# Cross-attention: the mask added by TensorE, softmax on VectorE from PSUM in halves

**Trace summary.** One profiled execution on the slowest core, in us unless ns is written; L12 is line 12 of the kernel. 1 busy time (PEld: TensorE's weight loads), 2 busy tenths in 40 slices (PEclk: granted clock), 3 DMA queues, 4 the chain that ended last, 5 costly groups with the idle time before them and its releaser, 6 DMA issues. The chain is left out here.

```text
span 518.3 us, 12724 instructions; the slowest of 8 cores (513.1 to 518.3 us)
## 1 busy us (share of the span) xinstructions
PE 478.3 (92%) x4671; PEld 405.5 (78%) x4671; DVE 454.2 (88%) x1591; ACT 347.4 (67%) x607; POOL 223.3 (43%) x266
## 2 busy tenths in 40 slices
PE   7979999999999999999999997794799999589997
PEld 5548788888888888888879976492797899489986
DVE  4767989999999999998989779999999999999970
ACT  1546888888888888888655562339846952973830
POOL 4068877777777777773443000100710440081010
PEclk9999999999999999999999887698599899969999
DMA  8333222222222222238199000000000000000000
GB/s 216 89 80 62 45 44 48 46 45 49 46 47 48 47 47 47 38 71 296 71 330 363 3 2 0 2 3 0 3 2 1 13 2 2 0 13 2 1 13 10
DMA packets 12682, 29.11 MB, mean 56 GB/s; under 512 B 4044, under 2 KB 6348, under 8 KB 11980
## 3 DMA queue, kind: packets, MB, share of 16 engines
q1 hardware_dynamic: 12620, 28.30, 20.6%
HBM read 18.72 MB, written 1.05 MB: 38 GB/s over the span
## 5 line engine op out<-in xcount | busy, mean ns | idle before, releaser
L316 PE MATMUL g_ps<-g_trig_r,b_uv 128*128 128x512 f32 x384 | 112.5, 401 | 0.0
L545 DVE CUSTOM_DVE_ANT_0 b_sx<-g_ps,b_odd 128x512 f32<-128x512 f32 x128 | 83.0, 686 | 14.8 <-ACT b_odd L445 13.5
L578 DVE TENSOR_TENSOR b_pT<-g_ps,b_pT 128x512 f16<-128x512 f32 x128 | 81.6, 679 | 0.8 <-ACT b_pT L456 0.8
L456 ACT CAST b_pT<-g_ps 128x512 f16<-128x512 f32 x128 | 68.8, 589 | 19.2 <-PE g_ps L327 19.1
L316 PEld LDWEIGHTS g_ps<-g_trig_r,b_uv 128*128 128x128 f32 x384 | 67.6, 188 | 11.0
L449 ACT ACTIVATE b_probs<-b_sx,b_nmax 128x1024 f32<-128x1024 f32 x64 | 74.2, 1160 | 1.1 <-DVE b_nmax L549 1.0
L327 PE MATMUL g_ps<-g_ident,b_probs 128*128 128x128 f32 x512 | 68.6, 277 | 0.4 <-DVE b_pT L578 0.3
L2054 POOL TENSOR_TENSOR g_bench<-g_room,g_bench 128x512 f32<-128x512 f32 x24 | 30.9, 1323 | 84.0 <-ACT g_bench L1893 84.0
L1752 PE MATMUL f_ps_h<-g_xrT,g_dn 128*128 128x128 f32 x512 | 60.6, 280 | 1.2 <-ACT g_room L1880 1.1
L1752 PEld LDWEIGHTS f_ps_h<-g_xrT,g_dn 128*128 128x128 f32 x512 | 59.4, 196 | 2.3 <-ACT g_room L1880 1.8
L327 PEld LDWEIGHTS g_ps<-g_ident,b_probs 128*128 128x128 f32 x512 | 54.9, 140 | 1.9 <-ACT b_probs L449 1.7
(11 more groups left out here) (240 smaller groups left out, 929.0 us busy)
## 6 DMA issues: line engine op xcount, KB each, us to landing
g_ks<-g_room SPq DMA_DIRECT2D x64, 64.0 KB, 2.4
g_dn<-in_f_dnT_dram SPq DMA_DIRECT2D x1, 4096.0 KB, 18.5
g_up<-in_f_up_dram SPq DMA_DIRECT2D x1, 4096.0 KB, 29.3
g_qv<-g_km SPq DMA_DIRECT2D x64, 32.0 KB
g_bench<-in_f_wqT_dram SPq DMA_DIRECT2D x1, 2048.0 KB, 8.9
g_room<-in_cross_dram SPq DMA_DIRECT2D x1, 2005.0 KB, 8.4
a_x<-in_x_dram SPq DMA_DIRECT2D x4, 256.0 KB, 6.4
g_qu<-g_xrT SPq DMA_DIRECT2D x32, 32.0 KB, 2.0
```

What stands on the lines that cost most here:

```text
L316: nc.tensor.matmul(ps_s[:, s % 2, w, :], uv[:, u, pu, w, q], trig_r[:, pt, w, :], start=(n == 0), stop=False)
L456: nc.scalar.copy(pT[:, s % RING, 0, 4 * g:4 * g + 4, :], ps_t[:, g, :].rearrange("p (j n) -> p j n", j=4)).then_inc(hi_done, 1)
L545: nc.vector.tensor_tensor_reduce(out=sx[:, s % 2, n * PAIRS:(n + 1) * PAIRS], in0=ps_s[:, s % 2, 0, :], in1=odd[:, s % 2, :], scale=SCALE, ...
L578: nc.vector.tensor_tensor(pT[:, s % RING, 1, keys_of, :], ps_t[:, g, :].rearrange("p (j n) -> p j n", j=4), pT[:, s % RING, 0, keys_of, :] ...
```

**Starting point.**

| | us |
|---|---|
| three timed runs | 519.58, 550.36 (median), 578.64 |
| profiled execution, its own time | 520.04 |
| its span, slowest core | 518.3 (cores: 513.1 to 518.3) |
| PE / PEld busy | 478.3 / 405.5 |
| DVE busy | 454.2 |
| ACT / POOL busy | 347.4 / 223.3 |
| cross-attention stage | about 257 to 325 |

**Task.**

```python
q = _ln(q, qn_w, qn_b) * scale
k = _ln(k, kn_w, kn_b)
attn = jnp.einsum('bihd,bjhd->bhij', q, k)
attn = jnp.where(padding_mask[:, None, None, :], attn, -jnp.inf)
p = jax.nn.softmax(attn, axis=-1)
ctx = jnp.einsum('bhij,bjhd->bihd', p, v).reshape(b, s1, c)
out = ctx @ Wo.T + bo
```

**Patch.** The bias becomes one bf16 row in SBUF, built by GpSimd. A matmul of one contraction row (ones times the bias row, repeated for the four heads) opens each bank's accumulation. VectorE takes maximum and difference from PSUM, each in two halves of eight heads, and the difference writes the scores to SBUF. The next tile's scores wait for the difference of the half that held their banks. One conversion instruction and the semaphore `sc_used` go.

```diff
-        nc.vector.tensor_scalar(self.mask_bias[:, 0, :], self.mask8[:, :], 1.0, 1e30, ALU.subtract, ALU.mult).then_inc(self.mask_ready, 1)
+
+    def mask(self, pool):
+        nc = self.nc
+        nc.gpsimd.memset(self.mask_ones[:, :], 1.0).then_inc(self.mask_ready, 1)
+        nc.gpsimd.tensor_scalar(self.mask_row[:, 0, :], self.mask8[:, :], 1.0, 1e30, ALU.subtract, ALU.mult).then_inc(self.mask_ready, 1)
...
-            def masked(i, groups):
-                u = i % 2
-                dve.wait_ge(keys.mask_ready, 1)
-                dve.wait_ge(sc_ready, i + 1)
+            def half_of(i, half):
+
+                return ps_s[:, 2 * half:2 * half + 2, 0:G * S2].rearrange("p g (h s) -> p g h s", s=S2)
+
+            def by_group(v):
+                return v.rearrange("p (g h) -> p g h", h=G)
+
+            def maxima(i, halves):
+                for half in halves:
+                    dve.wait_ge(sc_ready, 2 * i + half + 1)
+                    nc.vector.tensor_reduce(by_group(pm[:, i % 2, half * HC:(half + 1) * HC]), half_of(i, half), AX_X, ALU.max).then_inc(sm_max, 1)
+
+            def subtract(i):
                 if i >= 2:
 
                     dve.wait_ge(pT_ready, (i - 1) * NG)
-                for g in groups:
-                    last = nc.vector.tensor_tensor(sc[:, u, g * G:(g + 1) * G, :],
-                                                   ps_s[:, g, 0:G * S2].rearrange("p (h s) -> p h s", s=S2),
-                                                   bias[:, 0:1, :].to_broadcast([P, G, S2]), ALU.add)
-                if NG - 1 in groups:
-                    last.then_inc(sc_used, 1)
-
-            def softmax(i, groups=range(NG)):
-                u = i % 2
-                masked(i, groups)
-                dve.wait_ge(sc_used, i + 1)
-                nc.vector.tensor_reduce(pm[:, u, :], sc[:, u, :, :], AX_X, ALU.max).then_inc(sm_max, 1)
-                dve.wait_ge(sm_max, i + 1)
-                nc.vector.tensor_tensor(sc[:, u, :, :], sc[:, u, :, :], bc(pm[:, u, :], H, S2), ALU.subtract).then_inc(sub_ready, 1)
+                for half in range(2):
+                    heads = slice(half * HC, (half + 1) * HC)
+                    dve.wait_ge(sm_max, 2 * i + half + 1)
+                    nc.vector.tensor_tensor(sc[:, i % 2, heads, :].rearrange("p (g h) s -> p g h s", h=G), half_of(i, half),
+                                            by_group(pm[:, i % 2, heads]).unsqueeze(3).to_broadcast([P, 2, G, S2]),
+                                            ALU.subtract).then_inc(sub_ready, 1)
+
+            def softmax(i):
+                maxima(i, range(2))
+                subtract(i)
 
             def context(i):
                 u = i % 2
...
             softmax(2)
             context(0)
             copy_cT(0)
-            masked(3, range(2))
+            maxima(3, range(1))
             result(0)
             norm_result(0)
-            softmax(3, range(2, NG))
+            maxima(3, range(1, 2))
+            subtract(3)
             context(1)
 
             dve.wait_ge(sim_copied, 1)
...
 
             def exp(i):
                 u = i % 2
-                act.wait_ge(sub_ready, i + 1)
+                act.wait_ge(sub_ready, 2 * (i + 1))
                 nc.scalar.activation(sc[:, u, :, :], sc[:, u, :, :], ACT.Exp, scale=SCALE).then_inc(exp_done, 1)
 
             def copy_pT(i, groups):
...
             pool.wait_ge(consts, CONSTS * 16)
             pool.wait_ge(ctx_ready, H)
             keys.centred(pool)
+            keys.mask(pool)
 
             pool.wait_ge(z_ready, QTILES)
             for part in range(2):
...
                 mm.then_inc(qn_tr, 1)
 
             def scores(i):
+                if i == 0:
+                    pe.wait_ge(keys.mask_ready, 2)
                 pe.wait_ge(qT_low, i + 1)
-                if i >= 1:
-
-                    pe.wait_ge(sc_used, i)
                 for g in range(NG):
+                    if i >= 1 and g % 2 == 0:
+
+                        pe.wait_ge(sub_ready, 2 * (i - 1) + g // 2 + 1)
                     c, h0 = g * G // HC, g * G % HC
+                    nc.tensor.matmul(ps_s[:, g, 0:G * S2].rearrange("p (h s) -> p h s", s=S2), keys.mask_ones[0:1, :],
+                                     keys.mask_row[0:1, :, :].to_broadcast([1, G, S2]), start=True, stop=False)
                     for n, (pq, pk) in enumerate(((0, 0), (0, 1), (1, 0))):
                         mm = nc.tensor.matmul(ps_s[:, g, 0:G * S2], qT_r[:, pq, c, i * P:(i + 1) * P],
                                               kbd[:, pk, c, h0:h0 + G, :].rearrange("p h s -> p (h s)"),
-                                              start=(n == 0), stop=(n == 2))
-                mm.then_inc(sc_ready, 1)
+                                              start=False, stop=(n == 2))
+                    if g % 2 == 1:
+                        mm.then_inc(sc_ready, 1)
 
             def transposes(i, groups):
                 u = i % 2
...
 
             def norm_transposes(i):
 
-                pe.wait_ge(sc_used, QTILES)
+                pe.wait_ge(sub_ready, 2 * QTILES)
                 pe.wait_ge(xz_ready, i + 1)
                 if i == 1:
 
...
-        mask_bias = sb("g_mask_bias", [P, 1, S2])
+        mask_room = sb("g_mask_room", [P, 282], BF16)
+        mask_row, mask_ones = mask_room[:, 0:S2].unsqueeze(1), mask_room[:, P:2 * P]
```

More of the change, by code:

```diff
@@ L774, with __init__ @@
 class Keys:
-    def __init__(self, nc, sem, w, consts, mask8, x1, xrT, v_sb, mask_bias, wq_mean):
+    def __init__(self, nc, sem, w, consts, mask8, x1, xrT, v_sb, mask, wq_mean):
         self.nc, self.w, self.consts, self.mask8, self.x1 = nc, w, consts, mask8, x1
-        self.v_sb, self.mask_bias, self.wq_mean = v_sb, mask_bias, wq_mean
+        self.v_sb, self.wq_mean = v_sb, wq_mean
+        self.mask_row, self.mask_ones = mask
         flat = xrT[:, :, :].rearrange("p c n -> p (c n)")
@@ L1038, in cross_attention @@
         HV = DH + 1
-        bias, v_sb, kT_r = keys.mask_bias, keys.v_sb, keys.kT_r
+        v_sb, kT_r = keys.v_sb, keys.kT_r
         kbd = sb("d_kbd", [P, 2, KC, HC, S2], F32R)
@@ L1082, in cross_attention @@
         sc_ready = sem("d_sc_ready")
-        sc_used = sem("d_sc_used")
         sm_max = sem("d_sm_max")
@@ L2116, in sem @@
             return signals.enter_context(nc.semaphore(name))
-        keys = Keys(nc, sem, w, consts, mask8, x1, xrT, v_sb, mask_bias, wq_mean)
+        keys = Keys(nc, sem, w, consts, mask8, x1, xrT, v_sb, (mask_row, mask_ones), wq_mean)
         keys.ident = ident
```

**Forecast.** The prediction took TensorE to set the pace where the change acts, VectorE behind 303.54 us. Mask matmuls of 2.2 us minus 0.35, plus 0.8 for later transposes, gave +2.6 us on 519.6: 522 us, 518 to 526 in 8 of 10 cases.

**Outcome.** The kernel now needs 1.9% more time.

| | before | changed |
|---|---|---|
| time, us | 519.58 and 520.38 | 530.39 median (529.93 to 531.33) |
| ratio, 95% interval | | 1.019 [1.0154, 1.0227] |
| profiled execution / its span | 520.04 / 518.3 | 529.93 / 528.1 |
| cores | 513.1 to 518.3 | 518.2 to 528.1 |
| PE busy | 478.3 | 498.7 |

The account below looks back on a forecast made before the run.

Parts of the forecast that it names:

- the price of the sixteen one-row mask matmuls on TensorE: Score matmuls up to the first output transpose: about 0.14 us each, 0.55 us per tile, 2.2 us in all.
- TensorE sets the pace in this stage: From the scores to the transposes at 297.76 us: TensorE shows no gap, VectorE stands still 2.65 and 2.53 us.
- VectorE's gain falls into gaps: VectorE's passes per tile: from 4.5 to 3.05 us, 6 us less over four tiles, most of it lost in gaps.
- The mask conversion taken off VectorE: Before the scores: the 1.44 us conversion leaves VectorE, but its first sum waits for TensorE's products; gain 0.35 us.
- The later transposes of the first normalised result: After tile 3: they wait for one maximum and two differences, 1.4 us more, about 0.6 hidden, 0.8 us net.
- The prediction's own rival: TensorE's clock falls from 0.8 to half for 23 us: adds 14 us, 534 us; chance of over 2% slower 0.04.

Follow-up runs that it names:

- VectorE's part alone: The changed kernel without its sixteen mask matmuls, the mask left out of the scores, against the kernel before: 520.9 us against 520.4 us, ratio 1.0021.

**Why the prediction was wrong.**

It forecast 522 us (518 to 526), a change of half a per cent; measured were 530.4 us, 1.9% slower. The sum had 2.6 us where 10 came.

**The main cause is the price of the sixteen one-row mask matmuls on TensorE, 6.5 us in the stage (0.41 us each) in place of the 2.2 us forecast.** The prediction took 0.14 us for each, 2.2 us in all, from a row in which eight equal bf16 matmuls follow one another; that term of the sum is the step that failed. Between matmuls of 128 rows, a matmul of one row lengthened the group of three score products from 0.44 to 0.85 us, so it cost 0.41 us, and the first output transpose started 24.65 us behind the first matmul of the scores instead of 18.1 us. With these matmuls alone added to the old kernel the time ratio was 1.017 [1.0087, 1.0253]; with VectorE's halves alone, 1.0021 [0.999, 1.0052]; with the mask matmul over 128 rows, 1.0064 [1.0031, 1.0098]. Over 128 rows the mask matmul cost 0.12 us and the first output transpose came 2.0 us late, close to the 0.14 and 2.2 us of the prediction, which had sized the matmul from 128-row ones.

What is lost is part of the overlap of the weight loads. In the traces the load for the next product started 0.23 us behind the start of a one-row mask matmul, and together with a 128-row one. The change of data type is not the cause: one row in fp32r, the products' own type, gave 0.93 to 0.95 us per group. The Trainium skill says, under "Step-by-step: what each phase is for" in "TensorE: Matmul & The Clock Gate", that TensorE pulls weight loads ahead of running matmuls if their row groups don't conflict or if they go to the background weight buffer. In this kernel's traces the product's load started with the matmul ahead of it where both had 128 rows, and 0.23 us later where that one had one row; what in the array holds it back, no run here shows.

**That TensorE sets the pace in this stage was right**, and so was that VectorE's gain falls into gaps: even with the mask matmuls left out altogether, VectorE's halves made nothing faster (1.0021). Its work per tile fell from 4.5 to 2.9 us, and its two long gaps grew from 2.65 and 2.53 us to 3.80 and 4.81 us. Its passes took 0.80 and 0.79 us, and 2.9 us for four since they overlap a little; 0.76 and 3.05 us had been forecast.

**The mask conversion taken off VectorE** was to bring 0.35 us. The way from the start of TensorE's last products of the layer before (257.82 us, now 253.73 us) to the first scores (272.58, now 268.32 us) fell from 14.76 to 14.59 us on the slowest cores: 0.2 us.

**The later transposes of the first normalised result** were to cost 0.8 us net. Measured: 5.5 us from the output transpose before and 6.6 us now, 1.1 us more, and TensorE stands idle for 0.91 us just before them. On the core least disturbed, with VectorE's part alone, only 0.4 us of it reached the key search, and in time nothing beyond the interval. The mechanism was right and the size close.

**The sum left out what the clock does to the slowest core.** The undisturbed cores lost 6.9 us from the first score product to the key search (34.8 us against 27.9 us), while the time of the slowest core grew by 10 us. TensorE's granted clock falls to half (1.2 of 2.4 GHz) for a while in this part of the program in both kernels. Before, it did so mostly behind the start of the key search, where VectorE carries the chain. With the stage 7 us longer it held for 10.3 us or more of the stretch that TensorE paces without idle time on three cores, which took 39.3 to 41.8 us to the key search instead of 34.8 us; no core of the kernel before took more than 31.2 us in its two traced executions. That the longer stage drew the low clock in is not shown. The core that ended last lost its time elsewhere: its scores started 4.3 us earlier than on the slowest core before, and behind the key search it took 223.2 us against 214.7 us, with a granted clock of 0.81 at the end. That was not needed for the result: with both kernels run once more on one chip, no core of the traced executions lost time there, and the changed kernel took 530.5 to 534.0 us (and once 596.2 us) against 520.3 us.

The prediction's own rival, half clock in the stretch that TensorE paces, at 534 us, named this effect. It came on some cores and in part, 4.5 us to the key search on two and 7.0 us on a third, on top of the dearer matmuls. It also started from a clock of 0.8 in that stretch; the trace of the kernel before has 0.93 on the slowest core (272.6 to 297.8 us).

**What to carry to other kernels.**

Don't price a small matmul by a row of equal ones: look at when the next weight load starts. A matmul of one contraction row between full ones cost 0.41 us here, and the same sum over 128 rows of 1/128 cost 0.12 us. Before work moves from a waiting engine to the one it waits for, count that engine's idle time in the stage: here TensorE had almost none (24.97 of 25.2 us busy on the slowest core before), so what its matmuls cost came back in the time, and VectorE's saving did not.

**What the runs showed of the hardware.**

- The duration of the one-row matmul itself tells nothing: 302 ns at the median, and 306 ns over 128 rows. The cost is in the starts of its neighbours. The Trainium skill's table under "Why this matters for your kernels" in "TensorE: Matmul & The Clock Gate" says that a single matmul of 32 rows takes the time of one of 128. For the duration of one row the traces agree; in the stream it cost 0.29 us more per group than the same matmul over 128 rows.
- The granted clock had a third value. Busy time in the stretch from 480 us to the end, changed kernel, slowest core and then core 3 (from:to, length, busy of PE, PEld, DVE, ACT, POOL, then the granted clock, DMA share, GB/s):

```profile
480.00:528.00 48.00, 45.19 (x444) 38.72 (x442) 23.32 (x21) 16.86 (x41) 2.54 (x2) 0.81 0.02 7
```

```profile
480.00:519.00 39.00, 34.83 (x398) 30.39 (x397) 21.98 (x19) 15.60 (x38) 2.56 (x2) 1.00 0.02 8
```

- Stretches of 1 us between 480 and 511 us on the slowest core showed the same 0.81, so it is not a mean of half and full. It came in executions of four kernels (the changed one, either part alone, and the 128-row form), on two to four cores, which took 221 to 225 us behind the key search instead of 214 to 217 us. The three variants didn't show it in the traced execution of their second timing. It was not seen in either trace of the kernel before. Six of that kernel's executions took 528.6 to 530.9 us in one comparison and were not traced; their longest cores had a mean granted clock of 0.91, where traced cores with the 0.81 stretch and no mask matmuls, in the same comparison, had 0.91 to 0.93. So it probably had it there too, and the change is not what brings it on; shown it is not.
